# Layer 0 of a two-layer graph kernel without its own subtract, its last steps in another order, and the work between the layers spread anew

**Profiler page.** The page is one execution under the profiler, slowest core; times in us unless marked ns, Lnnn a source line. Parts: engine busy times, 40 slices in busy tenths (PEclk is TensorE's granted clock), DMA queues, the critical chain, the costliest instruction groups (busy, mean ns, idle before and its releaser), DMA issues.

```text
span 2343.4 us, 60995 instructions
## 1 busy us (share of the span) xinstructions
PE 1771.0 (76%) x14105; PEld 1632.4 (70%) x14106; DVE 2109.2 (90%) x4081; ACT 1384.5 (59%) x3509; POOL 1644.0 (70%) x1728
## 2 busy tenths in 40 slices
PE   0466666666666666666557999999999999999996
PEld 0466666666666666666447888888888888888885
DVE  5799999999999999999666988889888888888887
ACT  2266666666666666666783555555555555555555
POOL 3677777777777777777314777777777777777772
PEclk9999999999999999999857999999999999999998
DMA  4544444444444444444003333333333333333332
GB/s 126 146 128 129 133 125 127 129 129 132 128 133 128 124 128 133 128 132 129 23 0 96 62 60 59 59 59 59 58 59 59 58 59 59 58 59 58 59 60 66
DMA packets 338882, 214.19 MB, mean 91 GB/s; under 512 B 170832, under 2 KB 305339, under 8 KB 338828
## 3 DMA queue, kind: packets, MB, share of 16 engines
q0 software_dynamic: 53248, 112.57, 20.8%
q1 hardware_dynamic: 285580, 101.01, 16.9%
HBM read 201.38 MB, written 10.30 MB: 90 GB/s over the span
## 4 chain that ended last, share of the span: by engine, by line
POOL 49%; issue 22%; DVE 14%; DMA 7%; PE 3%; ACT 2%; SPq 1%; POOLq 1%; DVEq 1%; ACTq 0%
POOL msg L608 26%; POOL ring_h L586 23%; DMA ring_h<-h_dram,meta_g 5%; DVE seg_max L932 3%; DMA msg<-wx_dram,meta_g 2%; DVE sums L929 2%; DVE run_max L929 2%; PE sums L1179 1%; DVE onehot L913 1%; DVE prod L967 1%; DVE msg L950 1%; DVE onehot L976 1%; DVE prod L1083 1%; ACT sums L703 1%; POOL diff L597 1%
## 5 line engine op out<-in xcount | busy, mean ns | idle before, releaser
L608 POOL DMA_INDIRECT msg<-wx_dram,meta_g x832 | 790.5, 950 | 292.6 <-issue 246.9
L586 POOL DMA_INDIRECT ring_h<-h_dram,meta_g x832 | 812.6, 977 | 259.5 <-issue 257.7
L1179 PE MATMUL sums<-onehot,prod 128*128 128x128 f32 x3312 | 690.3, 292 | 27.0 <-ACT acc L674 11.8
L1179 PE MATMUL sums<-onehot,wgt 128*128 128x128 f32 x3312 | 671.0, 286 | 0.0
L1179 PEld LDWEIGHTS sums<-onehot,prod 128*128 128x128 f32 x3312 | 531.9, 202 | 73.6 <-issue 71.3
L1179 PEld LDWEIGHTS sums<-onehot,wgt 128*128 128x128 f32 x3312 | 533.5, 203 | 0.0
L1188 PE MATMUL banks<-beta_ident,msg 128*128 128x128 f32 x1664 | 244.4, 291 | 342.8 <-DVE msg L950 342.8
L1188 PEld LDWEIGHTS banks<-beta_ident,msg 128*128 128x128 f32 x1664 | 204.6, 194 | 383.2 <-DVE msg L950 332.4
L674 ACT ACTIVATE acc<-sums 128x1022 f32 x412 | 421.6, 1023 | 0.1
L703 ACT ACTIVATE sums<-ring_h 128x512 f32<-128x512 f32 x208 | 125.2, 602 | 385.4 <-DMA ring_h<-h_dram,meta_g 385.3
L929 DVE TENSOR_TENSOR_SCAN sums<-flags,seg_max,banks 4x512 f32<-4x512 bf16 x207 | 264.0, 1276 | 5.2 <-PE banks L1277 3.7
(11 more groups left out here) (166 smaller groups left out, 2667.0 us busy)
## 6 DMA issues: line engine op xcount, KB each, us to landing
msg<-in_edge_attr SPq DMA_DIRECT2D x207, 256.0 KB, 2.9
flags<-flag_dram SPq DMA_DIRECT2D x52, 512.2 KB
ring_h<-h_dram,meta_g POOLq DMA_INDIRECT x832
msg<-wx_dram,meta_g POOLq DMA_INDIRECT x832
window<-wx_dram SPq DMA_DIRECT2D x832, 2.0 KB
wx_dram<-msg SPq DMA_DIRECT2D x13, 272.0 KB, 2.4
nodes<-in_x SPq DMA_DIRECT2D x4, 768.0 KB, 8.2
h_dram<-wgt SPq DMA_DIRECT2D x12, 256.0 KB, 2.2
```

The source lines that it names most:

```text
L586: pool.indirect_dma_start(hg[:, s % HRING, b, :], None, h_dram, bass.IndirectOffsetOnAxis(ap=meta_g[:, s, b:b + 1], axis=0)).then_inc(L0[" ...
L608: pool.indirect_dma_start(msg[:, s, b, :], None, wx_dram, bass.IndirectOffsetOnAxis(ap=meta_g[:, s, b:b + 1], axis=0)).then_inc(L1["gather ...
L1179: ins = pe.matmul(where[:, j, bass.ds(off, P)], what[:, slot, b, :], onehot[:, s, b, :], start=(b == 0), stop=(b == GB - 1), skip_group_ch ...
```

**Old kernel.**

| what | value |
|---|---|
| time, median of 3 runs (lowest, highest) | 2346.74 us (2345.33, 2385.2) |
| profiled execution: its time, its span | 2345.14 us, 2343.4 us |
| VectorE busy | 2109.2 us (90%) |
| TensorE matmuls busy | 1771.0 us (76%) |
| GpSimd busy | 1644.0 us (70%) |
| ScalarE busy | 1384.5 us (59%) |
| chain that ended last, by engine | POOL 49%, issue 22%, DVE 14%, DMA 7%, PE 3%, ACT 2% |
| chain, by line | POOL msg L608 26%, POOL ring_h L586 23%, DMA ring_h 5% |
| mean granted TensorE clock | 0.948 of full speed |

**Computes.**

```python
def phm_linear(h, phm_rule, W, bias):
    H = jnp.einsum('nij,nab->iajb', phm_rule, W).reshape(D, D)
    return h @ H + bias

# layer 0
msg = x[src] + edge_attr
s = msg * beta
m = jax.ops.segment_max(s, dst, num_segments=N)
e = jnp.exp(s - m[dst])
denom = jax.ops.segment_sum(e, dst, num_segments=N)
alpha = e / denom[dst]
agg = jax.ops.segment_sum(msg * alpha, dst, num_segments=N)
out = phm_linear(agg, phm_rule, W, bias)
return out + x

# layer 1 (4 heads of 32): Wx = x @ W.T; logits from h_src and h_dst, leaky_relu,
# softmax over the edges of a node, weighted sum of h_src, elu

# both layers
h = jnp.maximum(_layernorm(x, axis=-1), 0.0)
x = x + _L0_gnn_ref(h, edge_attr_128, L0_gnn_phm_rule, L0_gnn_W, L0_gnn_bias, L0_gnn_beta, edge_index)
h = jnp.maximum(_layernorm(x, axis=-1), 0.0)
x = x + _L1_gnn_ref(h, L1_gnn_W, L1_gnn_a, edge_index)
```

**Change tried.** In layer 0, VectorE no longer subtracts. TensorE puts message times beta into a PSUM bank with one product of 512 columns and adds to it the negated maxima, turned by products with a negative identity. The forward scan writes its result over its own input in PSUM, and the carried value between groups is read from the backward scan's end. The Exps read bank `sums[:, 1, 0]`; the lifted rows lie in `bank[2]`. The last groups of layer 0 run in an order that is written out, as in layer 1, with two more banks for the sums of every other one of them.

Between the layers, the bias is added to the nodes on GpSimd, no longer by a matmul. The logarithms are taken in blocks of 4 and 9 batches and the exponentials too; a first logarithm of a single value stands before the last merge. GpSimd makes two products per batch (denominator and numerator times the seed), ScalarE copies one of them to PSUM, and VectorE combines them in one operation where it had two. The Newton steps of the layer norm have three operations where they had four. The first list of layer 1's gathers is loaded ahead of the table.

```diff
-        row_psum = sums[:, 1, 0, :]
+        shift_psum = sums[:, 1, 0, :]
         wgt_psum = sums[:, 1, 1, :]
         head_wgt = sums[:, 1, 0, 0:GB * H]
         head_run = sums[0:H, 1, 1, :]
         banks = ctx.enter_context(nc.psum_tensor("banks", [P, 4, GE], F32))
         bank = [banks[:, i, :] for i in range(4)]
-        own_sums, spare_sums = sums[:, 0, :, :], banks[:, 0:2, :]
+        row_psum = bank[2]
+        own_sums = sums[:, 0, :, :]
+        spare_sums0, spare_sums = banks[:, 2:4, :], banks[:, 0:2, :]
 
         iota_psum = bank[3][:, 0:P]
...
+            sp.wait_ge(L0["onehots"], NG)
+            for q in range(HRING):
+                sp.wait_ge(L0["gathered"][q], 64 * (NG // HRING))
+            load_lists(0, 0, 0, L1)
...
-                if s % HALF == 0:
+                if s % HALF == 0 and later(g, 1):
                     load_lists(g, s, use, L1)
...
             sweep_edges(pool, [(0, gather0)])
 
-            def polish0(b):
+            for u in range(WXB):
+                if u not in DVE_SLOTS:
+                    pool.wait_ge(ln0_sum[u], (NBAT - 1 - u) // WXB + 1)
+            pool.wait_ge(ln0_part, 3 * sum(b % WXB in DVE_SLOTS for b in range(NBAT)))
+
+            def add_bias(b):
+                t = 1 if b == NBAT - 1 else GB
+                tiles = nodes[:, b * GB:b * GB + t, :]
+                pool.tensor_tensor(tiles, tiles, bias_all[:, :].rearrange("p (a d) -> p a d", a=1).to_broadcast([P, t, D]),
+                                   ALU.add).then_inc(bias_added, 1)
+
+            straight(NBAT, [(0, add_bias)])
+
+            def near0(b):
                 w = LAST if b == NBAT - 1 else GE
+                seed = ring_h[:, b % HRING, 0:w]
                 pool.wait_ge(mid_seed, b + 1)
                 if b >= 2:
-                    pool.wait_ge(mid_inv, b - 1)
-                pool.tensor_tensor(diff[:, b % 2, 0:w], acc[:, 1, b * GE:b * GE + w], ring_h[:, b % HRING, 0:w], ALU.mult
-                                   ).then_inc(mid_near, 1)
-
-            straight(NBAT, [(0, polish0)])
+                    pool.wait_ge(mid_lifted, b - 1)
+                pool.tensor_tensor(diff[:, b % 2, 0:w], acc[:, 1, b * GE:b * GE + w], seed, ALU.mult).then_inc(mid_near, 1)
+                pool.wait_ge(mid_near, b + 1)
+                pool.tensor_tensor(seed, acc[:, 0, b * GE:b * GE + w], seed, ALU.mult).then_inc(mid_quot, 1)
+
+            straight(NBAT, [(0, near0)])
 
...
 
+
+            def logs(b):
+                if b < RING:
+                    return onehot[:, b, :, :].rearrange("p b n -> p (b n)")
...
                     act.wait_ge(L0["summed"], g - (WGT - 1))
-                act.activation(wgt[:, s % WGT, :, :], bank[2][:, :].rearrange("p (b d) -> p b d", b=GB), ACT.Exp)
+                act.activation(wgt[:, s % WGT, :, :], shift_psum.rearrange("p (b d) -> p b d", b=GB), ACT.Exp)
                 if later(g, 1):
                     act.wait_ge(L0["multiplied"], g)
-                act.activation(wgt_psum, bank[2][:, :], ACT.Exp).then_inc(L0["weighed"], 1)
+                act.activation(wgt_psum, shift_psum, ACT.Exp).then_inc(L0["weighed"], 1)
                 act.wait_ge(L0["dropped"], g + 1)
                 act.activation(scale[:, s:s + 1], drop[:, s:s + 1], ACT.Exp).then_inc(L0["factored"], 1)
 
-            def merge0(g, s, use):
-                merge(g, s, use, L0, None)
+            def merge0(g, s, use, where=own_sums):
+                merge(g, s, use, L0, None, where)
...
 
-            sweep_edges(act, [(5, merge0), (0, lift0), (3, weigh0)])
+            sweep_edges(act, [(5, merge0), (0, lift0), (3, weigh0)], until=NG - 1)
+            last(weigh0, 3)
+            last(merge0, 5)
+            last(weigh0, 2)
+            last(lift0, 0)
+            last(merge0, 4)
+            last(weigh0, 1)
+            last(merge0, 3, where=spare_sums0)
+            last(weigh0, 0)
+            last(merge0, 2)
+            last(merge0, 1, where=spare_sums0)
+            act.activation(spare[:, :], spare[:, :], ACT.Ln)
+            last(merge0, 0)
 
 
             act.wait_ge(L0["merged"], NG)
+
+            def log0(b):
+                w = LAST if b == NBAT - 1 else GE
+                act.activation(logs(b)[:, 0:w], acc[:, 1, b * GE:b * GE + w], ACT.Ln).then_inc(mid_log, 1)
 
             def seed0(b):
                 w = LAST if b == NBAT - 1 else GE
+                act.wait_ge(mid_log, b + 1)
                 if b >= HRING:
                     act.wait_ge(mid_out, b - HRING + 1)
-                near = ring_h[:, b % HRING, 0:w]
-                act.activation(near, acc[:, 1, b * GE:b * GE + w], ACT.Ln).then_inc(mid_log, 1)
-                act.wait_ge(mid_log, b + 1)
-                act.activation(bank[b % HRING][:, 0:w], near, ACT.Exp, scale=-1.0)
-                act.activation(near, near, ACT.Exp, scale=-1.0).then_inc(mid_seed, 1)
-
-            straight(NBAT, [(0, seed0)])
+                act.activation(ring_h[:, b % HRING, 0:w], logs(b)[:, 0:w], ACT.Exp, scale=-1.0).then_inc(mid_seed, 1)
+
+            def lift_near0(b):
+                w = LAST if b == NBAT - 1 else GE
+                act.wait_ge(mid_near, b + 1)
+                if b >= HRING:
+                    act.wait_ge(mid_agg, b - HRING + 1)
+                act.activation(bank[b % HRING][:, 0:w], diff[:, b % 2, 0:w], ACT.Copy).then_inc(mid_lifted, 1)
+
+            for b in range(HRING):
+                log0(b)
+            for b in range(HRING):
+                seed0(b)
+            for b in range(HRING - 1):
+                lift_near0(b)
+            for b in range(HRING, NBAT):
+                log0(b)
+            lift_near0(HRING - 1)
+            for b in range(HRING, NBAT):
+                seed0(b)
+                if b > HRING:
+                    lift_near0(b - 1)
+            lift_near0(NBAT - 1)
 
             act.wait_ge(normed, 2)
...
                 for step in range(3):
-                    link(dve.tensor_tensor(t, y, y, ALU.mult))
+                    link(dve.scalar_tensor_tensor(t, y, -0.5, y, ALU.mult, ALU.mult))
                     link(dve.tensor_tensor(t, t, v, ALU.mult))
-                    link(dve.tensor_scalar(t, t, -0.5, 1.5, ALU.mult, ALU.add))
-                    link(dve.tensor_tensor(y, y, t, ALU.mult))
+                    link(dve.scalar_tensor_tensor(y, t, 1.5, y, ALU.add, ALU.mult))
                 dve.scalar_tensor_tensor(norm[:, 1, :], mean_2[:, :], -0.5, y, ALU.mult, ALU.mult).then_inc(normed, 1)
...
+            dve.tensor_scalar(neg_ident[:, :], ident[:, :], -1.0, None, ALU.mult)
...
             def segment_max(g, s, use, k, n, data):
                 par = s % 2
-                run = run_max[0:n, par, :] if k is L0 else head_run
-                run_end = run_max[0:n, 1 - par, GE - 1:GE] if k is L0 else seg_max[0:n, 1 - par, GE - 1:GE]
+                run = data if k is L0 else head_run
+                run_end = seg_max[0:n, 1 - par, GE - 1:GE]
                 lo = s % HALF * GE
...
                                        ).then_inc(k["scanned"], 1)
                 dve.wait_ge(k["scanned"], 2 * g + 1)
+                if k is L0 and later(g, 2):
+                    dve.wait_ge(L0["unturned"], g - 1)
                 dve.tensor_tensor_scan(seg_max[0:n, par, ::-1], flag[:, GE:0:-1], run[:, ::-1], -BIG,
                                        ALU.add, ALU.max).then_inc(k["scanned"], 1)
                 dve.wait_ge(k["scanned"], 2 * g + 2)
...
 
             def maxima0(g, s, use):
-                par = s % 2
                 dve.wait_ge(L0["msgT"], g + 1)
-                segment_max(g, s, use, L0, P, bank[par][:, :])
-                if later(g, 2):
-                    dve.wait_ge(L0["unturned"], g - 1)
-                dve.tensor_tensor(diff[:, par, :], bank[par][:, :], seg_max[:, par, :], ALU.subtract
-                                  ).then_inc(L0["shifted"], 1)
+                segment_max(g, s, use, L0, P, bank[s % 2][:, :])
 
             def products0(g, s, use):
...
-            sweep_edges(dve, [(0, add0), (0, one_hot0), (3, products0), (1, maxima0)])
...
-            dve.wait_ge(L0["merged"], NG)
-
-            def divide0(b):
+            sweep_edges(dve, [(0, add0), (0, one_hot0), (3, products0), (1, maxima0)], until=NG - 1)
+            last(products0, 3)
+            last(maxima0, 1)
+            last(one_hot0, 0)
+            last(add0, 0)
+            last(products0, 2)
+            last(maxima0, 0)
+            last(products0, 1)
+            last(products0, 0)
+
+
+            dve.tensor_scalar(phm_neg[:, :], phm[:, :, :].rearrange("p j b -> p (j b)"), -1.0, None, ALU.mult
+                              ).then_inc(phm_turned, 1)
+
+            def quotient0(b):
                 w = LAST if b == NBAT - 1 else GE
-                near = bank[b % HRING][:, 0:w]
-                dve.wait_ge(mid_near, b + 1)
```

(76 more changed lines are left out.)

**Forecast.** The prediction took GpSimd's gathers to bound layer 0 once VectorE lost its subtract. Its terms, 28 + 6 + 19 + 3 = 56 us off 2346.7, gave 2291 us, range 2280 to 2313.

**Effect.** Faster: a run takes 1.2% less time than it did.

The changed kernel takes 2317.96 us (median of 4 runs, 2317.77 to 2318.22) against a median of 2347.24 us before; the ratio is 0.9878, with a 95% interval of 0.9859 to 0.9897. One of the 4 runs before was in the chip's slower state (2385.2 us), and the ratio leaves it out. The change is worth about 29 us. The forecast was 2291 us with a range of 2280 to 2313 us, so the time lies outside the range, and only about half of the forecast 56 us came.

The account below looks back on a forecast made before the run.

Parts of the forecast that it names:

- 28 us for the layer: Layer 0: without the subtract, GpSimd's gathers become the bound, 1,038 us where they lasted 1,066 us; 28 us off.
- the forecast's way to a slower kernel: Layer 0: TensorE's chain could take 5.4 us per group, adding 60 us, kernel near 2355 us; chance of slower 0.02.
- Adding the bias on GpSimd, some 15 us, hides behind the last merges.: Between the layers: the bias additions, some 15 us on GpSimd, would be hidden behind layer 0's last merges.
- 6 off: Last gather to division: new order and second banks would bring 22.4 us to about 16 us.
- The division: Between the layers: fewer table loads, two GpSimd products per batch at 2.25 us; 61 us becomes 42, 19 off.
- about 3 us: After the division: shorter Newton steps and the earlier list for layer 1 would bring about 3 us.

**Why the prediction was right in half and wrong in half.**

**The main cause of the gain: VectorE lost its subtract, and the gathers took over as the bound.** The forecast said that layer 0's pitch would go from VectorE's 5.12 us per group to GpSimd's own 4.98 and no further, 28 us for the layer instead of the 125 us that the subtract's time adds up to. Measured: 4.99 us, and the stretch of the gathers went from 1065.9 to 1038.7 us. With the subtract alone put back as an operation whose result nobody reads, the changed kernel took 2345.84 us, 28 us more than its 2317.96 us, and VectorE again had no idle time in front of its next addition. In that trace 26.4 us of the difference lie between the first gather and the division. With the subtract gone, VectorE waited 58.5 us of 700 for gathered rows. TensorE's extra work, the forecast's way to a slower kernel, was hidden: it is busy 953 us of the 1038, and the pitch stays GpSimd's. The forecast had also added up this way wrongly: layer 0 grown by 60 us, with the other 28 us off, gives some 2379 us and not 2355.

**What the forecast did not see in that gain: it needed the scan's move to PSUM.** With the forward scan writing to SBUF, the one-line difference, the kernel took 2444.73 us, 4.1% slower than before the change. A gather that begins during a backward scan with both operands in SBUF ends 0.75 us after that scan, in three kernels of this study; with one operand in PSUM layer 0 shows no such hold and the gathers' mean is 944 ns. The forecast said nothing of the scan's new place. Its 28 us for the layer rest on gathers that meet nothing, and that they met nothing was luck: the change had moved the scan as well. The Trainium skill's page "SBUF — State Buffer", section "Who interferes with whom", says that a VectorE instruction with two SBUF inputs contends with a GpSimd instruction that reads SBUF. Its section "SBUF: two separate sides" says that the one that starts first has the shared pair of ports for the whole instruction and the other is blocked in full. The traces agree, with the held gather 1.86 us long instead of 0.94.

**The step that failed: "Adding the bias on GpSimd, some 15 us, hides behind the last merges."** The additions had their 15 us, but they did not hide. VectorE's drop, a one-column operation with all its operands in SBUF, began 1.5 us after the first addition and took 13.14 us instead of 0.22; ScalarE, TensorE and the last groups stood behind it. A scan with one operand in PSUM, which ran beside the first addition in the same trace, took its usual 1.22 us. In the kernel with the scan's result in SBUF, where that scan has both operands there, the same additions held the scan for 14.30 us. The stretch from the last gather to the division grew from 22.4 to 37.0 us, where 16 had been forecast. This is the main cause of the miss: with the same additions started only after the last drop, the kernel took 2301.47 us, 16.5 us less (15.5 us by the ratios to the kernel before), and lay inside the forecast's range. With the additions left where they were, but each waiting for the one before it, it took 2304.86 us, and the drops took 1.0 us at most. So neither the amount of GpSimd's work nor its place as such cost the time, but 13 operations in a row without a gap. The page of the Trainium skill named above, "SBUF — State Buffer", section "SBUF: two separate sides", has the first one keep the ports "for the whole instruction". Here the hold outlasted the single addition of about 1.2 us and went on to the end of the run of 13, which is longer than the page says.

**Mis-sized: the new order of the last groups, "6 off".** It was worth nothing. With the additions out of the way, the loop's own order and one pair of banks took 2301.45 us, the written-out order with two pairs 2301.47 us. The last merges start closer together (3.1 us apart instead of 4.1), but the last lift of gathered rows stands behind an exponential in the new order and ran 2.0 us later (1109.57 against 1107.58 us). That the one cancels the other is read from the traces and was not tested apart. The forecast had shown no row for these 6 us, and did not mention what stands ahead of the last lift in ScalarE's fixed order.

**The division: right.** 44.4 us where 42 was forecast and 61.2 was measured before. Three table loads of 1.28 us are left behind the early one, and GpSimd's two products of 1.09 and 1.27 us set 2.40 us per batch, where 2.25 had been taken for both; over eight batches that is 1.2 us of the 2.4 us between 44.4 and 42, and the last steps took 6.3 us where 5 had been put.

**The rest, "about 3 us", did not come.** The shorter Newton steps saved 0.7 us (5.1 to 4.4). The early list saved nothing that lasts, as the first gather of layer 1 now waits for the table's last store instead: 4.9 us from the last copy to the gather, where it had been 5.1. The phase that makes the table was 1.1 us longer and layer 1 2.1 us longer, and their causes stay open. With the same layer 1 code its time went from 1092.7 to 1097.7 us over the kernels of this study, so 2.1 us says little.

The forecast's sum of 56 us thus loses 20.6 us in the stretch behind the gathers (14.1 by the held drop, 6.5 by an order that gains nothing) and some 8 us in small terms (2.2 in the division, 3.2 in the steps up to layer 1, 2.1 in layer 1, 0.5 up to the last gather), and keeps the 27.2 and 16.8 us that the kernel has.

**What to carry to other kernels.**

Before work is moved to GpSimd behind a transfer or a loop, look in the trace for VectorE operations with two operands in SBUF that lie in the same stretch, however small: a long run of GpSimd operations without a gap can hold them for the whole run, while a wait between the operations limits it to one. And the other way round, a VectorE operation with both operands in SBUF holds gathers that GpSimd issues; one operand in PSUM frees them, which matters most when VectorE has just become fast enough to wait for those gathers. When work comes off the bounding engine, price the gain by the next engine's own pitch (4.99 us against 5.12 here), not by the work removed.

**What the runs showed of the hardware that was not expected.**

- A VectorE operation on 1 column with its operands in SBUF took 13.14 us beside 13 GpSimd additions in a row, and 1.00 us when those had a wait between them. A 512-column scan took 14.30 us beside them with both operands in SBUF (15.17 us in the kernel that has the subtract too), and its usual 1.22 us with one in PSUM.
- The end of a held gather follows the end of the scan by 0.75 us, whether the gather began 0.93 us into the scan (1.05 us long) or 0.11 us into it (1.86 us long). From 300 to 1000 us this held, to 0.02 us, for all 137 such gathers of the kernel before and for 110 of 114 with the scan's result in SBUF; the other 4 began within 0.03 us of the scan's start and were not held. With one operand in PSUM none of the 124 gathers that began during a scan was longer than usual.
- The cost of such a hold depends on the phase of two engines. It made the gathers 0.11 us per group longer in the kernel before (pitch 5.12 us), 0.34 us with the same VectorE work beside the changed kernel's other steps (pitch 5.32 us), and 0.66 us where VectorE has time to wait (pitch 5.62 us, 127 us in all).
- After TensorE had idled for 13.41 us, the next product of eight passes took 2.07 us instead of 1.16. The granted clock was 0.50 of full speed (1.2 GHz) from 1116 to 1128 us and 1.00 from 1128 to 1132 us.
